# One transformer block on 8 cores: a new order of the same operations

### Which function is being tuned?

```python
mod = (_silu(L0_c) @ L0_wmod).reshape(L0_c.shape[0], 6, 1, -1)
sa, ca, ga, sb, cb, gb = (mod[:, n] for n in range(6))
ga = (2 * (ga >= 0) - 1) * jnp.maximum(jnp.abs(ga), 0.25)      # gb alike
h = _layernorm(x) * (1 + ca) + sa                              # x: 2 x 2048 x 256
x = x + ga * attention(h)
h = _layernorm(x) * (1 + cb) + sb
x = x + gb * ffn(h)
# attention: q, k, v, g = projections of h (256 x 256 each, with bias), 16 heads of 16
#   q, k = elu(rope(q)) + 1, elu(rope(k)) + 1
#   over chunks of 64 tokens:  S += k^T v;  Z += sum k;  out = sigmoid(g) * (q S) / (q Z + 1e-6)
#   then out @ Wo.T + bo
# ffn: up, gate, down (1024 wide), each weight made ternary: clip(round(W / mean|W|), -1, 1) * mean|W|
#   (silu(h @ up.T) * (h @ gate.T)) @ down.T
```

### What was edited?

No operation is added or dropped. The lists of calls are put in another order on all five queues: the DMA issues (modulation weights ahead of groups 3 and 4 and of the key weights), ScalarE and VectorE (the key weights' casts after the modulation), and, around the own groups' attention, ternary casts and several TensorE calls. The core of the diff:

```diff
@@ DMA issues
             load_x(ORDER[0])
             load_biases()
+            load_x(ORDER[2])
             load_x(ORDER[1])
-            load_x(ORDER[2])
             sp.dma_start(small[:], small_t).then_inc(s_small, 16)
+            sp.dma_start(wmod_t[:], chunked(w_mod_a)).then_inc(s_wmod_a, 16)
+            load_x(ORDER[3])
+            load_x(ORDER[4])
             sp.dma_start(wa32[:, :, K], chunked(w_k)).then_inc(s_wk, 16)
-            sp.dma_start(wmod_t[:], chunked(w_mod_a)).then_inc(s_wmod_a, 16)
-            load_x(ORDER[4])
-            load_x(ORDER[3])
             sp.dma_start(wa32[:, :, D:4 * D], chunked(w_vqg)).then_inc(s_wvqg, 16)
...
@@ ScalarE
             condition()
-            key_weights_high()
             normalise(0)
             normalise(1)
             normalise(2)
             modulate_first(0)
+            key_weights_high()
             modulate_first(1)
+            modulate_first(2)
             weights_high()
-            modulate_first(2)
...
             attention_rows(1, 0)
+            load_silu()
+            attention_rows(1, 1)
             modulate(0)
             silu(0, 0)
...
@@ VectorE
             condition()
-            key_weights_low()
...
             modulation()
             tile_stats(3)
             tile_stats(4)
             mean_var(2)
             norm_high(0)
+            key_weights_low()
             norm_high(1)
...
             normalise_second(0, 0)
+            gate_num(1, 0)
+            gate_num(1, 1)
+            divide(1, 0)
+            divide(1, 1)
             normalise_second(0, 1)
             ternary(3)
             modulate(0)
             modulate_low(0)
-            gate_num(1, 0)
-            gate_num(1, 1)
-            divide(1, 0)
-            divide(1, 1)
...
+            silu_gate(0, 2)
+            silu_gate(0, 3)
             ternary(4)
             ternary(5)
...
+            gate_first()
             split_last()
-            gate_first()
             finish(0)
@@ TensorE
             turn_rows(0)
+            keep_busy(6)
             turn_rows(1)
-            keep_busy(6)
...
             sum_prefix(4)
+            sum_prefix(5)
+            project_half("v", 7)
             numerator_states(0)
-            sum_prefix(5)
             numerator(0)
-            project_half("v", 7)
+            project_half("g", 7)
             turn_output(0, 0)
             turn_output(0, 1)
             sum_kv(1)
             project_output(0, 0)
+            turn_queries(1)
             project_output(0, 1)
-            project_half("g", 7)
-            turn_queries(1)
-            turn_norm(0, 0)
-            turn_norm(0, 1)
             numerator_states(1)
             numerator(1)
-            up_gate(0, 0)
+            turn_norm(0, 0)
             turn_output(1, 0)
-            up_gate(0, 1)
+            turn_norm(0, 1)
             turn_output(1, 1)
             project_output(1, 0)
             project_output(1, 1)
+            up_gate(0, 0)
+            up_gate(0, 1)
+            turn_norm(1, 0)
+            turn_norm(1, 1)
             up_gate(0, 2)
             up_gate(0, 3)
-            turn_norm(1, 0)
-            turn_norm(1, 1)
+            up_gate(1, 0)
+            up_gate(1, 1)
             down(0, 0)
             down(0, 1)
-            up_gate(1, 0)
-            up_gate(1, 1)
             up_gate(1, 2)
```

More of the change, by code:

```diff
@@ L289, in _ @@
             sp.dma_start(rope[:], rope_t).then_inc(s_rope, 16)
+            load_x(ORDER[7])
             sp.dma_start(wf32[:, 0].rearrange("p (c e) -> p c e", c=DC), chunked(w_up)).then_inc(s_wf[0], 16)
-            load_x(ORDER[7])
             load_x(ORDER[6])
+            sp.dma_start(wmod[:], chunked(w_mod_b)).then_inc(s_wmod_b, 16)
             sp.dma_start(wf32[:, 1].rearrange("p (c e) -> p c e", c=DC), chunked(w_gate)).then_inc(s_wf[1], 16)
-            sp.dma_start(wmod[:], chunked(w_mod_b)).then_inc(s_wmod_b, 16)
-            sp.dma_start(mask[:], mask_t).then_inc(s_mask, 16)
             sp.dma_start(wf32[:, 2].rearrange("p (e d) -> p e d", e=EC), w_down.rearrange("(e p) d -> p e d", p=P)).then_inc(s_wf[2], 16)
@@ L298, in _ @@
             sp.dma_start(bo_rows[:], b_out.broadcast_to([P, D])).then_inc(s_wo, 16)
+            sp.dma_start(mask[:], mask_t).then_inc(s_mask, 16)
             sp.wait_ge(first_made, 1)
@@ L393, in _ @@
             add_rope(0)
+            add_rope(1)
             norm_low(3)
-            add_rope(1)
-            add_rope(2)
             norm_factors(3)
@@ L399, in _ @@
             norm_low(4)
+            add_rope(2)
             add_rope(3)
+            output_weights()
             add_rope(4)
@@ L403, in _ @@
             norm_low(6)
+            add_rope(5)
+            norm_low(7)
             bias_residual(0)
-            add_rope(5)
             add_rope(6)
-            norm_low(7)
-            output_weights()
             add_rope(7)
@@ L413, in _ @@
             add_state(0, 3)
-            bias_residual(1)
             add_rope(8)
@@ L422, in _ @@
             inverse_std(0, 1)
+            bias_residual(1)
+            inverse_std(1, 0)
+            inverse_std(1, 1)
             split_hidden(0, 0)
             split_hidden(0, 1)
-            inverse_std(1, 0)
-            inverse_std(1, 1)
             split_hidden(0, 2)
@@ L581, in _ @@
             modulate_first(3)
+            modulate_first(4)
+            values(0)
             sign(0)
             sign(1)
+            sum_abs(0)
+            values(1)
             exp(0)
[L585 to L590, removed]
             exp(1)
-            exp(2)
             normalise(5)
             normalise(6)
+            sum_abs(1)
+            modulate_first(5)
+            gate_magnitudes()
             normalise(7)
-            gate_magnitudes()
-            modulate_first(5)
             values(2)
+            exp(2)
+            sign(2)
+            sign(3)
             exp(3)
+            values(6)
+            sum_abs(2)
             modulate_first(6)
             sign(4)
+            gate_tanh(0)
+            sign(5)
+            modulate_first(7)
             exp(4)
[L603 to L608, removed]
             exp(5)
+            values(3)
             sum_abs(3)
@@ L612, in _ @@
             sum_abs(5)
-            values(3)
+            values(4)
+            exp(6)
+            exp(7)
             queries(0)
-            exp(6)
-            values(4)
-            exp(7)
             values(5)
+            values(7)
             exp(8)
-            values(7)
+            exp(9)
             attention_rows(0, 0)
+            gate_tanh(1)
             attention_rows(0, 1)
-            exp(9)
             queries(1)
-            gate_tanh(1)
+            attention_rows(1, 0)
+            load_silu()
+            attention_rows(1, 1)
             modulate(0)
             silu(0, 0)
-            attention_rows(1, 0)
             silu(0, 1)
             hidden_high(0, 0)
-            attention_rows(1, 1)
+            down_gates()
+            modulate(1)
             hidden_high(0, 1)
             silu(0, 2)
-            down_gates()
             silu(0, 3)
-            modulate(1)
-            load_silu()
             silu(1, 0)
@@ L640, in _ @@
             hidden_high(0, 3)
+            silu(1, 1)
             hidden_high(1, 0)
-            silu(1, 1)
-            hidden_high(1, 1)
             silu(1, 2)
             silu(1, 3)
+            hidden_high(1, 1)
             hidden_high(1, 2)
@@ L908, in _ @@
             mean_var(0)
+            bias_low()
             tile_stats(1)
             tile_stats(2)
-            scale_valid()
             mean_var(1)
-            bias_low()
+            spread_valid(0)
             condition()
-            key_weights_low()
-            spread_valid(0)
-            spread_valid(1)
+            spread_condition()
             modulation()
@@ L922, in _ @@
             norm_high(0)
+            key_weights_low()
             norm_high(1)
+            scale_valid()
             weights_low(0)
+            weights_low(1)
             norm_high(2)
-            weights_low(1)
             rotate(0)
             rotate(1)
-            cut_above(0)
             norm_high(3)
             tile_stats(5)
-            elu_one(0)
-            rotate(2)
+            spread_valid(1)
             tile_stats(6)
             mean_var(3)
+            tile_stats(7)
+            cut_above(0)
             cut_above(1)
-            cut_above(2)
-            spread_condition()
-            tile_stats(7)
             mean_var(4)
             norm_high(4)
+            elu_one(0)
             elu_one(1)
+            rotate(2)
+            rotate(3)
+            cut_above(2)
+            cut_above(3)
+            spread_valid(2)
+            gate_signs()
             elu_one(2)
-            rotate(3)
-            spread_valid(2)
             rotate(4)
-            cut_above(3)
-            gate_signs()
             elu_one(3)
+            norm_high(5)
+            rotate(5)
```

(68 more changed lines are left out.)

### Where does the old version spend its time?

One profiled execution on the slowest core, in us unless ns is written; L12 is line 12 of the kernel. 1 busy time (PEld: TensorE's weight loads), 2 busy tenths in 40 slices (PEclk: granted clock), 3 DMA queues, 4 the chain that ended last, 5 costly groups with the idle time before them and its releaser, 6 DMA issues.

```text
span 100.4 us, 2288 instructions; the slowest of 8 cores (98.4 to 100.4 us)
## 1 busy us (share of the span) xinstructions
PE 81.5 (81%) x866; PEld 68.6 (68%) x866; DVE 76.3 (76%) x185; ACT 63.7 (63%) x111; POOL 55.3 (55%) x68
## 2 busy tenths in 40 slices
PE   0000895899999999999999989694699999999960
PEld 0000592588888779888888867582589887888840
DVE  0459279794989999989969959999989978225541
ACT  5405818989699899997993625721866544866000
POOL 7237202985479795579892898066002840397240
PEclk9999999999999999999999999999999999999999
DMA  1898999999998000000000000000000000000014
GB/s 61 171 299 216 249 310 345 349 326 316 293 325 255 28 0 3 7 0 0 0 0 7 0 10 0 0 7 0 0 3 7 0 0 0 0 0 7 0 64 145
DMA packets 5503, 9.54 MB, mean 95 GB/s; under 512 B 370, under 2 KB 3314, under 8 KB 5492
## 3 DMA queue, kind: packets, MB, share of 16 engines
q1 hardware_dynamic: 5492, 9.40, 30.6%
HBM read 8.87 MB, written 0.52 MB: 94 GB/s over the span
## 4 chain that ended last, share of the span: by engine, by line
PE 66%; DVE 13%; DMA 9%; POOL 4%; issue 3%; SPq 2%; DVEq 0%; POOLq 0%
PE bank L1090 9%; DMA wmod_t<-in_w_mod_a 9%; PE bank L1092 8%; PE bank L1094 8%; PE bank L1253 7%; PE bank L1254 7%; PE bank L1098 4%; PE bank L1133 4%; PE bank L1060 4%; PE bank L1273 3%; PE bank L1271 3%; POOL state L355 2%; PE bank L1220 2%; PE bank L1047 2%; PE bank L1037 2%
## 5 line engine op out<-in xcount | busy, mean ns | idle before, releaser
L1090 PE MATMUL bank<-wa_hi,n_hi 128*128 128x256 f16 x80 | 22.9, 286 | 0.8 <-DVE n_lo L673 0.8
L1092 PE MATMUL bank<-wa_lo,n_hi 128*128 128x256 f16 x80 | 22.8, 285 | 0.0
L1094 PE MATMUL bank<-wa_hi,n_lo 128*128 128x256 f16 x80 | 22.7, 284 | 0.0
L379 POOL TENSOR_TENSOR wa<-n 128x512 f16<-128x512 f32 x7 | 8.5, 1239 | 14.2 <-ACT n L561 14.2
L1060 PE MATMUL bank<-small,n 128*128 128x128 f32 x32 | 6.7, 354 | 11.3 <-ACT n L530 10.5
L1253 PE MATMUL bank<-n_hi,w 128*128 128x256 f16 x64 | 14.2, 273 | 0.7 <-DVE n_lo L871 0.7
L338 POOL TENSOR_TENSOR rot<-rot,neg 128x512 f32<-128x512 f32 x10 | 13.4, 1349 | 1.5 <-DVE neg L687 1.4
L1254 PE MATMUL bank<-n_lo,w 128*128 128x256 f16 x64 | 14.2, 273 | 0.0
L1060 PEld LDWEIGHTS bank<-small,n 128*128 128x128 f32 x32 | 4.7, 179 | 12.9 <-issue 10.8
L344 POOL TENSOR_TENSOR n_lo<-o,n_hi 128x512 f16<-128x512 f32 x7 | 9.3, 1322 | 5.7 <-DVE n_hi L670 5.7
L328 POOL TENSOR_TENSOR rstd<-var_s,minus_half 128x4 f32<-128x4 f32 (+1 forms) x5 | 6.1, 1210 | 10.6 <-DVE var_s L665 10.4
(11 more groups left out here) (124 smaller groups left out, 203.8 us busy)
## 6 DMA issues: line engine op xcount, KB each, us to landing
x_sb<-in_x SPq DMA_DIRECT2D x8, 256.0 KB, 9.4
wf<-in_w_up SPq DMA_DIRECT2D x1, 1024.0 KB, 11.9
wf<-in_w_gate SPq DMA_DIRECT2D x1, 1024.0 KB, 14.8
wmod<-in_w_mod_b SPq DMA_DIRECT2D x1, 1024.0 KB, 17.6
wf<-in_w_down SPq DMA_DIRECT2D x1, 1024.0 KB, 19.0
wa<-in_w_vqg SPq DMA_DIRECT2D x1, 768.0 KB, 11.3
wmod_t<-in_w_mod_a SPq DMA_DIRECT2D x1, 512.0 KB, 8.9
wa<-in_w_k SPq DMA_DIRECT2D x1, 256.0 KB, 5.2
```

The costliest lines, as they stand in the source:

```text
L379: nc.gpsimd.tensor_tensor(hid_lo[:, i, 2 * p:2 * p + 2], hid[:, p], hid_hi[:, i, 2 * p:2 * p + 2], ALU.subtract)\
L1090: nc.tensor.matmul(dst[:, s], n1_hi[:, g, c, toks], wa_hi[:, c, cols], start=s == 0 and c == 0, stop=False, skip_group_check=True)
L1092: nc.tensor.matmul(dst[:, s], n1_hi[:, g, c, toks], wa_lo[:, c, cols], start=False, stop=False, skip_group_check=True)
L1094: nc.tensor.matmul(dst[:, s], n1_lo[:, g, c, toks], wa_hi[:, c, cols], start=False, stop=False, skip_group_check=True)
```

### What were the times without the change?

| | before |
|---|---|
| median of 3 runs | 101.42 us (101.38 to 102.0) |
| the profiled execution's span | 100.4 us on the slowest core, 98.4 to 100.4 over the cores |
| TensorE matmul busy | 81.5 us, 81% |
| VectorE / ScalarE / GpSimd busy | 76.3 / 63.7 / 55.3 us |
| share of the chain that ended last | TensorE 66%, VectorE 13%, DMA 9% (all of it the load of `wmod_t`), GpSimd 4% |
| DMA rate in the slices from 7.5 to 17.5 us | 216, 249, 310, 345 GB/s |
| loads, KB | each `x` group 256, small 199, `w_k` 256, `wmod_t` 512, `w_vqg` 768 |

### What was predicted before the run?

The prediction took TensorE to bound the kernel, with only the start and the own groups' attention able to move the time. Its sum was 101.4 - 0.5 - 0.9 = 100.0 us, range 98.4 to 101.9 us.

### What happened to the run time?

New time over old: 1.0078, so slower.

| | before | after |
|---|---|---|
| median, 20 executions each | 101.40 us (100.64 to 102.85) | 102.19 us (101.60 to 103.01) |
| ratio to before, 95% interval | | 1.0078 [1.0052, 1.0104] |
| span of the profiled execution, by core | 98.4 to 100.4 us | 97.3 to 100.0 us |
| first projection on TensorE, by core | 16.7 to 18.3 us | 16.1 to 17.1 us |
| mean granted clock of the cores | 0.983 to 1.000 | 0.949 to 0.980 |

The change made the kernel slower by 0.8 us, 0.8%. The profiled executions do not show this in their spans: the one of before has an unusually slow core.

The account below looks back on a forecast made before the run.

Parts of the forecast that it names:

- The first projection starts 0.5 us earlier: Start: net gain of 0.5 us, with the first projection at about 17.5 us instead of 17.99 us.
- the modulation weights: Start: taking the 256 KB of key weights from in front of them brings them 1.0 to 1.2 us earlier.
- The key weights' casts: Start: 0.63 us on ScalarE and about as much on VectorE, formerly hidden, join the chain between modulation and first projection.
- Only the start and the own groups' attention can move the time: Whole kernel: TensorE is full from 20 to 57 and 73 to 96 us, so only these two stretches matter.
- The attention gains 0.9 us: Own groups' attention, 60 to 73 us: first up and gate product about 1.8 us later, break-even 2.7 us; net gain 0.9 us.
- The wait for group 7's division: Group 7's attention: a new wait of about 1.4 us appears before the first up and gate product.
- The ternary casts have slack: Later ternary casts: they have slack; no time was counted for them.
- The strongest counter-case: Key weights near 17 us, first projection 18.7 us, holes about 1 us: 102.8 us; chance 0.16 for slower by over 1%.

Follow-up runs that it names:

- second half of the change alone: Kernel before, with the changed order of calls only behind the last prefix sums (group 7's attention and feed-forward part); 102.90 us, ratio to before 1.0139.
- first half of the change alone: Changed kernel, with the old order of group 7's attention and feed-forward part put back behind the last prefix sums; 102.13 us, ratio to before 1.0069.

### Why was the prediction wrong?

**The main cause: TensorE's clock falls just as the projections begin, because six constant products were moved one call earlier.** These products serve only to keep TensorE busy. With only that move made in the kernel before, it became slower by 0.75% (interval 0.39% to 1.10%). That this equals the cost of the whole change (0.78%) is chance, as the whole change also holds the gains and losses below. With only that move taken back in the changed kernel, three executions took 100.4 to 100.9 us instead of the 101.6 to 103.0 us of the changed kernel, and no core had the early fall any more, against seven of eight. By the medians (102.2 and 100.5 us, timed in different comparisons) that is about 1.7 us of the 2.2 us between the forecast of 100.0 us and the measured time. In the changed kernel the granted clock stood at 0.50 between 16 and 20 us on the slowest core, and 17 matmuls were executed where the one core without this fall executed 34. The Trainium skill, page "TensorE: Matmul & The Clock Gate", section "What's actually happening", says that half rate is the default and that activity releases it. The traces agree: on the slowest core of the kernel before, the products of a projection stood 0.21 us apart, half rate, until 23.5 us and 0.11 us apart afterwards. The products that had filled the time up to the projections now ran before it, and TensorE waited 1.45 and 1.18 us in it. The diff showed this move, and the prediction had no term for it.

**The metric is the slowest core, and the falls are a lottery among eight.** In the changed kernel 64 of 144 cores (18 executions) had a mean clock below 0.97, with a median span of 99.8 us; of before, none of 96 or 152 in two comparisons. In the profiled execution the cores below 0.97 are the six that had both an early fall and one near 70 us. In 16 of the 18 executions a core below 0.97 was the slowest; in the other two it was a core whose clock is shown as 1.000. The median core lost only 0.4 us (98.8 to 99.2 us), the slowest one 0.9 to 1.1 us (99.2 or 99.4 to 100.3 us).

**"The first projection starts 0.5 us earlier": right in direction, too small.** It starts about 0.9 us earlier over the cores (16.6 instead of 17.5 us). The prediction had the modulation weights 1.0 to 1.2 us earlier, by bytes alone; they were used 1.5 us earlier by the median of the cores and 2.35 us earlier if the slowest cores are compared. The key weights' casts joined the chain as forecast.

**"Only the start and the own groups' attention can move the time": wrong.** In the stretch from the first projection to group 6's output turn, a core with a steady clock needed 43.7 us where before needed 44.1 to 44.6 us, and did 1.53 us of projection more in it. Of these about 2.0 us, 0.67 us are the shortened waits at its end (0.40 and 0.83 us down to 0.56 us). At its head the kernel before waited too, on a core whose clock was up, after the first projected unit:

```profile
19.20 0.84 PE L1060 MATMUL bank<-small,n 128*128 128x128 f32 x4 [0.78 <-ACT n L530]
```

The changed kernel's core with the steady clock has no wait there. On cores with the early fall the same stretch took 44.9 to 46.4 us, so the clock took 1.2 to 2.7 us back.

**"The attention gains 0.9 us": wrong in sign.** From group 6's output turn to the last product the old order took 33.46 or 33.47 us on every core. The new order took 33.34 to 34.10 us although one projection of 1.53 us had left the stretch: 1.4 to 2.2 us lost, against 0.67 us gained ahead of it. The second half of the change alone made the kernel 1.39% slower. Three costs were missing or too small. (1) The wait for group 7's division was 1.80 us, forecast as 1.4 us, and a wait of 0.63 us for the states came on top. A wait of 0.81 us for group 7's queries, which the prediction did not list, went away, as did that of 0.73 us and most of that of 0.65 us; still the waits of the stretch grew from 2.19 to 3.26 us on the core with a steady clock. (2) The call that loads ScalarE's table was put between two halves of a copy that TensorE waits for; with the clock steady, putting it back behind the copies shortened the stretch from 33.35 to 32.38 us. The load takes 1.28 us in the trace (1283 ns by the Trainium skill, page "ScalarE activation tables: per-element evaluation and per-set limits", section "What a function is on this engine", which agrees). The diff showed the new place. (3) In these waits the clock fell near 70 us on seven of eight cores. With nine filling products in them it fell on none, the stretch took 33.34 or 33.35 us on all, and the kernel took 101.3 us, 0.3% over the kernel before instead of 0.8%; the intervals of the two overlap.

**"The ternary casts have slack": held.** TensorE's busy digits stay at 9, 90% or more, from 75 us until the products end.

**Why the sum misled.** The terms at a steady clock, 0.9 us at the start, 2.0 us in the middle and 1.4 us lost behind it, give an estimate of 99.9 us, near the 100.0 us that was forecast. That is luck: the 2.0 us were in no term, and the attention had the wrong sign. (Without the early fall, but with the late one, 100.4 to 100.9 us were measured.) The clock then took 1.2 us or more early and up to 0.76 us late on most cores, and one of the worst cores sets the time. The strongest counter-case named late key weights, a first projection at 18.7 us and holes of about 1 us in the full stretch; the key weights were in time, the first projection started at 16.1 to 17.1 us, and TensorE's only wait from there to group 6's output turn was 0.56 us on the slowest core. What stays open is how the early fall and the second half's loss combine: the first half of the change alone cost 0.7 us and the second half alone 1.4 us, together they cost 0.8 us, and only a wait of 0.79 us in the first is known to be made by the mixture of the two orders.

### What carries over to other kernels?

Treat products that only keep the engine busy as part of the schedule: here they helped where they ended close to the first real products, and waits of 1.45 and 1.18 us between the two undid them. For each reordering on a bottleneck engine, list the waits that it opens as well as those it closes, and look for table loads between two parts of a result that this engine waits for. On eight cores judge by the slowest, and look at each core's clock before any difference of a few tenths is explained by the order.

### What did the runs show that was not expected?

The granted clock reads 1.00 before its first recorded rise, although TensorE runs at half rate. On the slowest core of before, every slice is 9, yet its first projections are 0.21 us apart until 23.5 us, and 0.11 us apart afterwards. So the column alone hides a late first rise; the distance of equal matmuls shows it. It costs like a fall: with the first half of the change alone, two such cores spanned 99.6 and 100.1 us where two that rose earlier and kept the clock spanned 97.1 and 97.6 us. One such core remained with the constant products back in their old place (45.3 us from the first projection to group 6's output turn, where the others took 43.5 to 44.0 us). The kernel before has such cores too, its slowest one among them.

A loss on some of the cores counts in full when the slowest one is the metric: one moved call of 2.5 us in idle time, on a path on which nothing waits for its result, cost 0.75%.
